# Attention b: three of eight tiles of queries by DRAM in place of four, and three banks in turn for sums and turned tiles

### What is the reference?

```python
S, NH = 1024, 16
c, cp = x @ W_c, x @ W_cp
q = concat([cp @ W_qc, rope(cp @ W_qr)])        # per head 128 + 64
k = concat([c @ W_kc, rope(x @ W_kr)])
scores = einsum('bhqd,bhkd->bhqk', q, k) * scale
scores = where(causal, -inf, scores)
probs = softmax(scores)
attn = einsum('bhqk,bhkd->bhqd', probs, c @ W_v)
out = (attn + io) @ W_o
```

### What does the change do?

The tiles of queries with qt 4 no longer go by DRAM: TensorE turns them too, in two parts (four tiles of keys and one), and ScalarE copies both parts out. In the last pair of heads qt 5 is also turned by TensorE. So 23 units of 64 go by DRAM in place of 32. There are two staging places in place of three. The banks 4, 5 and 6 are used in turn by every turned part and every sum, in the order of TensorE's program, and each use waits for the copy of the use three before. The order of the last pair's tiles, the lag that the model of time gives a unit by DRAM (16 in place of 13), and the round of each sum change with it. `pT_b` grows from 512 to 640 columns a head; units with qt from 5 share the two large places, whichever way they go.

```diff
-    LONG = 4
-    LAST = (7, 6, 0, 5, 1, 4, 2, 3)
-    SLOTS = 3
-    AWAY = 13.0
+    LAST = (0, 7, 1, 6, 2, 5, 4, 3)
+    AWAY, AWAY_LAST = (5, 6, 7), (7, 6)
+    SLOTS, SMALL = 2, 5
+    LAG = 16.0
+    RING = (4, 5, 6)
...
+    def place(self, u):
+        units = self.small if u in self.small else self.large
+        n = units.index(u)
+        return n % 2, units[n - 2] if n >= 2 else None
...
-            here = [self.steps[i - 4][0]] if self.short_sum(i) else []
-            if late and late[0] in ready and not here and (ready[late[0]] <= now or i >= self.NS + 4):
-                here.append(late.pop(0))
-            for u in here:
+            if 4 <= i < self.NS + 4 and not self.is_away[i - 4] and self.steps[i - 4][1] == 1:
+                due.append(self.steps[i - 4][0])
+            u = None
+            for v in due:
+                if v in self.small or not any(x < v for x in late):
+                    u = v
+                    break
+            if u is not None:
+                due.remove(u)
+            elif late and late[0] in ready and (ready[late[0]] <= now or i >= self.NS + 4 or
+                                                any(v in self.large and v > late[0] for v in due)):
+                if not any(v in self.large and v < late[0] for v in due):
+                    u = late.pop(0)
+            if u is not None:
+                self.pv_at[i] = u
                 now += 0.25 * (self.units[u][1] + 1)
...
+        uses = []
+        for r in range(self.rounds):
+            if 2 <= r < self.NS + 2 and not self.is_away[r - 2]:
+                uses += [("turn", self.turned_before[r - 2] + c) for c in range(self.n_ch[r - 2])]
+            if r in self.pv_at:
+                uses.append(("sum", self.pv_at[r]))
+        self.bank = {x: self.RING[n % 3] for n, x in enumerate(uses)}
+        self.before = {x: uses[n - 3] for n, x in enumerate(uses) if n >= 3}
...
+    def ring_free(pe, use):
+        what, n = od.before.get(use, ("none", 0))
+        if what == "turn":
+            pe.wait_ge(s("out"), n + 1)
+        elif what == "sum":
+            pe.wait_ge(s("o_out"), od.pv_of[n])
...
-                if 2 <= i < NS + 2 and not is_long[i - 2]:
-                    n = od.short_before[i - 2]
+                if 2 <= i < NS + 2 and not is_away[i - 2]:
                     pe.wait_ge(s("exp"), i - 1)
-                    if n >= 2:
-                        pe.wait_ge(s("out"), n - 1)
-                    for b in range(qt_of[i - 2] + 1):
-                        ins = pe.transpose(k.ps[:, 4 + n % 2, b * P:(b + 1) * P], probs_of(i - 2, b * P, (b + 1) * P), k.ident[:, :])
-                    ins.then_inc(s("turned"), 1)
+                    for c in range(od.n_ch[i - 2]):
+                        n = od.turned_before[i - 2] + c
+                        ring_free(pe, ("turn", n))
+                        for b in range(4 * c, min(4 * c + 4, qt_of[i - 2] + 1)):
+                            ins = pe.transpose(k.ps[:, od.bank["turn", n], (b % 4) * P:(b % 4 + 1) * P],
+                                               probs_of(i - 2, b * P, (b + 1) * P), k.ident[:, :])
+                        ins.then_inc(s("turned"), 1)
...
-                    if od.pv_of[u] > 1:
-                        pe.wait_ge(s("o_out"), od.pv_of[u] - 1)
+                    ring_free(pe, ("sum", u))
...
-                            ins = pe.matmul(k.ps[KVL * jj:KVL * (jj + 1), 6, 0:P], k.c_tok[:, b, :], p, start=(b == 0), stop=(b == qt))
+                            ins = pe.matmul(k.ps[KVL * jj:KVL * (jj + 1), od.bank["sum", u], 0:P], k.c_tok[:, b, :], p,
+                                            start=(b == 0), stop=(b == qt))
...
-                k.staged = [xs[:, 0:S], xs[:, S:2 * S], sb("staged", [P, S], F32, w)[:, :]]
+                k.staged = [xs[:, 0:S], xs[:, S:2 * S]]
```

More of the change, by code:

```diff
@@ L2056, in __init__ @@
                       for qt in (self.FIRST if g == 0 else self.LAST if g == pairs - 1 else self.MIDDLE)]
+        self.away_units = [u for u, (g, qt) in enumerate(self.units) if qt in (self.AWAY if g < pairs - 1 else self.AWAY_LAST)]
         self.steps = [(u, j) for u in range(len(self.units)) for j in range(2)]
@@ L2059, in __init__ @@
         self.NS = len(self.steps)
-        self.is_long = [qt >= self.LONG for qt in self.qt_of]
+        self.is_away = [u in self.away_units for u, _ in self.steps]
         self.n_ch = [1 if q < 4 else 2 for q in self.qt_of]
         self.first_ch = [sum(self.n_ch[:i]) for i in range(self.NS + 1)]
-        self.short_before = [sum(not x for x in self.is_long[:i]) for i in range(self.NS + 1)]
-        self.long_before = [sum(self.is_long[:i]) for i in range(self.NS + 1)]
-        self.long_units = [u for u, (_, qt) in enumerate(self.units) if qt >= self.LONG]
@@ L2066, in __init__ @@
[L2066 to L2072, removed]
+        self.turned_before = [sum(n for n, x in zip(self.n_ch[:i], self.is_away) if not x) for i in range(self.NS + 1)]
+        self.away_before = [sum(self.is_away[:i]) for i in range(self.NS + 1)]
+        self.small = [u for u, (_, qt) in enumerate(self.units) if qt < self.SMALL]
+        self.large = [u for u, (_, qt) in enumerate(self.units) if qt >= self.SMALL]
@@ L2073, in __init__, with plan @@
+        self.plan()
+    def place(self, u):
+        units = self.small if u in self.small else self.large
+        n = units.index(u)
+        return n % 2, units[n - 2] if n >= 2 else None
+    def plan(self):
+        now, ready, late, due, self.pv_at, done = 0.0, {}, list(self.away_units), [], {}, 0
         i = 0
-        while len(sum(self.pv_at.values(), [])) < len(self.units):
+        while done < len(self.units):
             if i < self.NS:
                 now += 0.2 + 0.23 * (self.qt_of[i] + 1)
-                end.append(now)
@@ L2078, in __init__ @@
                 u, j = self.steps[i]
-                if j == 1:
-                    ready[u] = now + self.AWAY
-            if 2 <= i < self.NS + 2 and not self.is_long[i - 2]:
+                if j == 1 and self.is_away[i]:
+                    ready[u] = now + self.LAG
+            if 2 <= i < self.NS + 2 and not self.is_away[i - 2]:
                 now += 0.12 * (self.qt_of[i - 2] + 1)
-            here = [self.steps[i - 4][0]] if self.short_sum(i) else []
-            if late and late[0] in ready and not here and (ready[late[0]] <= now or i >= self.NS + 4):
-                here.append(late.pop(0))
@@ L2087, in __init__ @@
+            if u is not None:
+                self.pv_at[i] = u
                 now += 0.25 * (self.units[u][1] + 1)
-            if here:
-                self.pv_at[i] = here
+                done += 1
             if i < self.NS and i % 16 in (1, 3, 5, 7):
@@ L2093, in __init__ @@
         self.rounds = i + 1
[L2094 to L2099, removed]
+        order = [self.pv_at[r] for r in sorted(self.pv_at)]
+        self.pv_of = {u: n + 1 for n, u in enumerate(order)}
+        self.pairs_out = [max(self.pv_of[u] for u, (h, _) in enumerate(self.units) if h <= g) for g in range(NH // 2)]
+        uses = []
[6 more added lines that the diff above has]
+        self.before = {x: uses[n - 3] for n, x in enumerate(uses) if n >= 3}
 def attend_b(nc, k, queries):
     s, od = queries.s, queries.order
-    units, steps, qt_of, first_ch, NS, is_long = od.units, od.steps, od.qt_of, od.first_ch, od.NS, od.is_long
+    units, steps, qt_of, first_ch, NS, is_away = od.units, od.steps, od.qt_of, od.first_ch, od.NS, od.is_away
     SLOTS = od.SLOTS
-    slots_per_short = 2
-    long_at = {u: n for n, u in enumerate(od.long_units)}
-    short_at = {u: n for n, u in enumerate(od.short_units)}
+    away_at = {u: n for n, u in enumerate(od.away_units)}
     def scores_of(i):
@@ L2124, in staged, with turned_probs @@
         w = width(u)
-        return k.staged[od.long_before[i] % SLOTS][:, 0:4 * w].rearrange("p (i w) -> p i w", i=4)
+        return k.staged[od.away_before[i] % SLOTS][:, 0:4 * w].rearrange("p (i w) -> p i w", i=4)
     def away(u):
         w = width(u)
-        return k.scratch[long_at[u] % 3, :, 0:8 * w]
+        return k.scratch[away_at[u] % 3, :, 0:8 * w]
     def long_probs(u):
-        return k.pT_long[long_at[u] % 2].rearrange("p (i x) -> p i x", i=4)
+        return k.pT_long[od.place(u)[0]].rearrange("p (i x) -> p i x", i=4)
     def freed(eng, i):
         m = sum(1 for n in range(i) if first_ch[n] < first_ch[i + 1] - 6)
[L2138 to L2141, removed]
+        if od.turned_before[m]:
+            eng.wait_ge(s("turned"), od.turned_before[m])
+        if od.away_before[m]:
+            eng.wait_ge(s("blocks"), od.away_before[m])
+    def turned_probs(u, j, b, n):
+        at, _ = od.place(u)
+        if u in od.small:
+            return k.pT_short[:, at, j, b * P:(b + n) * P]
+        return k.pT_long[at][:, j * S + b * P:j * S + (b + n) * P]
+    def ring_free(pe, use):
[4 more added lines that the diff above has]
```

(64 more changed lines are left out.)

### What did one profiled run look like?

How to read it: one execution, slowest core, us unless ns; L and a number is a source line. 1 busy time by engine, 2 the same in 40 slices (tenths; PEclk the granted TensorE clock), 3 DMA queues, 4 the chain that set the end, 5 groups by cost and what they waited for, 6 DMA issues and landing times. The chain is left out here.

```text
span 762.8 us, 12692 instructions
## 1 busy us (share of the span) xinstructions
PE 632.6 (83%) x4588; PEld 446.5 (59%) x4588; DVE 505.6 (66%) x924; ACT 397.7 (52%) x833; POOL 182.9 (24%) x157
## 2 busy tenths in 40 slices
PE   3999889998678789796698989898888867778886
PEld 2655434333467647574566666666666555567775
DVE  5665878893876864767466666767575763447866
ACT  1556757786279532354345545545454532533784
POOL 4001211121133000172233415251614302223300
PEclk9998989999899999799899989999999985988998
DMA  3000120000290010227866757676767767700001
GB/s 124 1 2 2 39 76 2 3 3 0 60 348 2 7 66 15 84 90 193 206 168 177 194 144 190 184 181 171 196 174 183 192 196 188 197 12 1 1 1 55
DMA packets 64633, 78.73 MB, mean 103 GB/s; under 512 B 5820, under 2 KB 57276, under 8 KB 63932
## 3 DMA queue, kind: packets, MB, share of 16 engines
q1 hardware_dynamic: 62812, 73.41, 35.3%
q10 hardware_dynamic: 1760, 4.52, 2.2%
HBM read 42.92 MB, written 30.41 MB: 96 GB/s over the span
## 5 line engine op out<-in xcount | busy, mean ns | idle before, releaser
L2243 ACT ACTIVATE prob_b<-banks,nmax 128x128 f32<-128x128 f32 (+7 forms) x128 | 94.7, 740 | 92.2 <-DVE nmax L2210 90.9
L2210 DVE TENSOR_REDUCE nmax<-banks 128x1 f32<-128x128 f32 (+7 forms) x128 | 94.7, 741 | 60.4 <-PE banks L2168 60.1
L591 DVE TENSOR_REDUCE nmp<-banks 128x2 f32<-128x1024 f32 (+3 forms) x96 | 87.8, 953 | 21.1 <-PE banks L480 16.9
L2164 PE MATMUL banks<-k_hl,q_hl 128*128 128x512 f32 (+2 forms) x192 | 77.9, 406 | 14.5 <-ACT prob_b L2243 8.4
L687 ACT ACTIVATE pT_a<-banks 128x512 f32<-128x512 f32 (+3 forms) x136 | 58.4, 482 | 29.2 <-PE banks L504 28.3
L2165 PE MATMUL banks<-k_hl,q_hl 128*128 128x512 f32 (+2 forms) x192 | 69.3, 361 | 0.0
L2166 PE MATMUL banks<-k_hl,q_hl 128*128 128x512 f32 (+2 forms) x192 | 69.2, 360 | 0.0
L2236 ACT ACTIVATE pT_b<-banks 128x128 f32<-128x128 f32 (+3 forms) x64 | 27.8, 435 | 79.2 <-PE banks L2176 75.2
L1768 POOL TENSOR_TENSOR qs<-xn,cos 128x512 f32<-128x512 f32 x28 | 35.7, 1276 | 103.2 <-ACT xn L1747 102.9
L2194 PE MATMUL banks<-w_vo,c_tok 128*64 128x128 f32 x440 | 34.3, 318 | 31.3 <-DVE oT_b L2204 17.5
L385 POOL TENSOR_SCALAR_AFFINE_SELECT pT_a<-pT_a 128x512 f32<-128x512 f32 x32 | 22.5, 707 | 151.2 <-ACT pT_a L687 128.4
(11 more groups left out here) (311 smaller groups left out, 1415.6 us busy)
## 6 DMA issues: line engine op xcount, KB each, us to landing
w_vo<-blocks_away SPq DMA_DIRECT2D x28, 256.0 KB, 5.2
pT_long<-blocks_away SPq DMA_DIRECT2D x28, 224.0 KB, 4.5
blocks_away<-x SPq DMA_DIRECT2D x11, 512.0 KB, 3.3
w_vo<-blocks_away SPq DMA_DIRECT2D x28, 192.0 KB, 4.9
pT_long<-blocks_away SPq DMA_DIRECT2D x28, 160.0 KB, 3.6
blocks_away<-x SPq DMA_DIRECT2D x10, 448.0 KB, 4.3
blocks_away<-x SPq DMA_DIRECT2D x11, 384.0 KB, 2.7
qs<-xn ACTq DMA_DIRECT2D x28, 128.0 KB, 4.3
```

The costliest lines, as they stand in the source:

```text
L591: dve.tensor_reduce(k.nmp[:, u % 2, ch, qt % 4, 2 * p:2 * p + 2], max_banks(i)[:, :, 0:n], AX.X, ALU.max, negate=True).then_inc(s("max"), 1)
L2164: pe.matmul(bank, hi, k.k_hi[:, c0:c0 + n], start=True, stop=False)
L2210: dve.tensor_reduce(k.nmax[:, qt_of[i], h:h + 1], scores_of(i), AX.X, ALU.max, negate=True).then_inc(s("max"), 1)
L2243: act.activation(probs_of(i, 0, (qt_of[i] + 1) * P), scores_of(i), ACT.Exp, bias=k.nmax[:, qt_of[i], h:h + 1], accum_out=k.den[:, qt_of[i] ...
```

### How long did it take before?

| | before |
|---|---|
| median of three runs | 764.58 us (764.13 to 764.66) |
| the profiled execution | 764.61 us |
| its span in the trace | 762.8 us |
| mean granted clock of TensorE | 0.932 |
| TensorE busy | 632.6 us (83%) |
| VectorE busy | 505.6 us (66%) |
| ScalarE busy | 397.7 us (52%) |
| moved by DMA | 78.73 MB |

### What was expected?

Attention b was taken as bound by TensorE and what it waits for. Waits 29 us off, turning 15 on, 14 net, less 5 given back: 9 us net, so 755.5 us, range 747 to 764.

### Did it help?

Run time went down by 4.4%.

| | before | after |
|---|---|---|
| median | 764.36 us (760.78 to 764.66, 4 runs) | 730.09 us (727.36 to 730.76, 4 runs) |
| ratio, 95% interval | | 0.9555 (0.9518 to 0.9593) |
| the profiled execution, its span | 764.61, 762.8 us | 730.76, 729.0 us |
| TensorE busy | 632.6 us (83%) | 628.2 us (86%) |
| moved by DMA | 78.73 MB | 66.68 MB |

The change made the kernel 34 us faster, 4.5%, almost four times the 9 us that were forecast. In the two profiled executions 29.4 of the 33.8 us lie inside attention b's steps. The other 4.4 us lie in code that the change doesn't touch (2.8 ahead, 1.6 behind). Attention b's steps began between 313.9 and 319.0 us in the eight profiles of this study, so those 2.8 us are no effect of the change.

The account below looks back on a forecast made before the run.

Parts of the forecast that it names:

- 15 us for the banks: Attention b: a sum finds one of three banks, so about 15 of 18.7 us of waits for VectorE's copy go.
- 14 us for the trip by DRAM: Attention b: fewer bytes by DRAM, lag 16 and the new last pair take about 14 of 20.8 us of DMA waits.
- the next limit: Attention b: freed TensorE meets the exp freeing a score bank or the turned part freeing a ring bank; 5 us given back.
- Its own way to the other side: Banks in turn tie turned parts to VectorE's copies, sums to ScalarE's; waits return, turning stays, near 770 us; slower 0.16.
- VectorE is not the limit and counts only through the waits: Attention b: VectorE loses eighteen block transposes, 15 us, ScalarE gains about as much in copies; both count only through waits.
- 15 us of turning on the path: Attention b: TensorE turns 92 more tiles at 0.18 us each, adding about 15 us on the path.
- a granted clock of 0.64 in the last pair: Last pair's opening with its two largest tiles: TensorE busy only 16.7 of 25 us at a clock of 0.64.

### Why was the prediction wrong?

The direction was right: TensorE waited less in attention b, and the turning that was added cost less than that. The size was wrong, 9 us forecast against 34 measured. Of the two terms that were to bring the gain, 15 us for the banks and 14 us for the trip by DRAM, the first was worth nothing that was measured and the second was far too small.

**A sum finds one of three banks, so 15 of the 18.7 us of waits for VectorE's copy go: this step failed.** The wait went to zero and the time didn't follow. With the three banks put into the old kernel alone it took 766.7 us against 764.4, a ratio of 1.0024 (0.9989 to 1.0059), and with the one sum bank put back into the new kernel 732.7 against 730.1, with intervals that overlap. TensorE met the same late VectorE a few instructions on, at the exp that frees a score bank: in the first of these runs that wait grew by 12.1 us, and the waits for blocks by 7.7. The prediction gave back 5 us for the next limit. Its own way to the other side, that the copy wait returns in new places, is what happened to this term, though at the score banks and at the blocks and not at the three banks in turn. The prediction read the instruction at which TensorE stopped as the cause. The rows show VectorE's list behind it: a subtraction of 1.2 us that took 2.6 to 2.8 us in most middle pairs, a normalization and a maximum.

**VectorE is not the limit and counts only through the waits: true of the averages, and the waits were priced at the wrong place.** VectorE is busy two thirds of the time, but at the end of most pairs it is what TensorE waits for.

**Fewer tiles by DRAM, a lag of 16 and the new last order take 14 of 20.8 us of waits for blocks away: this step failed too, and it made the number too small.** The waits for blocks fell by 17.0 us, close to the forecast, but the worth was not in them. From the old kernel with three banks (766.7 us) to the new one (730.1) these parts gave 36.6 us net of the turning, so 48 to 50 us gross, an estimate with the price of turning below. The lag alone, with three banks and four of eight tiles by DRAM, gave 16 us by the ratios and 20 by the medians, nearly all in the five middle pairs of heads (208.8 to 189.3 us), with the waits for blocks in them almost unchanged (8.7 to 7.5 us). In these pairs the waits for the exp fell by 5.1 us, those for ScalarE's copy of the query products by 4.0 us, TensorE's busy time by 9.5 us with the clock up from 0.97 to 1.00, and VectorE's subtraction ran at 1.23 us every time in place of 1.84 on average.

**15 us of turning on the path: close, a little high, but it did not show.** The same turning done twice for 80 tiles cost 10 to 11 us, so the 92 added tiles cost 11.5 to 13. Yet in all steps of attention b together TensorE was busy 292.9 us after and 293.0 before. It stood at the lower clock for 54 us of these steps before and for 30 us after. Were it busy throughout those 24 us, this is 12 us of work at the full clock, an estimate and an upper bound.

**What the sum left out: the clock.** The prediction quoted a granted clock of 0.64 in the last pair and gave it no price. Before the change TensorE waited 3.8, 3.3 and 3.0 us for blocks there, and behind such waits it ran at 0.50, where a product of a sum took 0.115 us in place of 0.064. In the last pair the change took 8.7 us of waits for blocks away and raised the mean clock from 0.77 to 0.86, in the second pair 5.1 us and from 0.90 to 0.98. The Trainium skill, "TensorE: Matmul & The Clock Gate", section "HAM oscillation — how this bites in real kernels", tells of a matmul kernel whose groups restart at the half clock behind each wait for a DMA. The trace agrees, with 0.50 behind the waits of 3.8 and 3.3 us. A higher clock is not in itself a shorter time: with the three banks alone the last pair had a mean clock of 0.87 in place of 0.77 and took 60.0 us in place of 59.7, with more idle time.

**The sum, added up in the two profiles.** The waits that the prediction named fell by 23.9 us net (18.7 for the copy and 17.0 for blocks off, 11.8 for the exp on), against 24 forecast (15 and 14 off, 5 on). That the total fits is luck, as the runs told above show that its terms do not. The 25 us that were missing are the 15 of turning that did not show as busy time, some 5 us of smaller waits that it did not name, and 4.4 us outside attention b's steps, in code that the change doesn't touch.

**The main cause.** Two parts of the change carry it: the sums of the two largest tiles placed two rounds later in TensorE's program in all pairs but the last, and fewer large tiles by DRAM, with the last pair's order and the two staging places that go with them. With three banks in all four kernels, the medians are 766.7 us with neither, 746.5 with the lag alone, 739.9 with the fewer tiles alone, and 730.1 with both. The lag is worth 16 to 20 us alone and 10 to 12 in addition, the fewer tiles 23 to 27 alone and 16 to 20 in addition. In the profiles the steps of attention b alone took 353.6, 332.8, 329.0 and 321.7 us, which puts the lag in addition at 7 us and the fewer tiles in addition at 11. The fewer tiles work in the last pair (60.0 to 47.9 us) and the middle ones (208.8 to 197.2), the lag in the middle ones, and the second pair needs both (49.9 to 42.5 us). By what way they work in the middle pairs is only partly shown. Either part alone left the waits for blocks there as they were (8.7 us with neither, 7.5 and 9.0), while the waits for the exp fell from 14.8 to 9.7 and 4.1 us, the clock rose from 0.97 to 1.00, and the subtraction no longer met GpSimd's addition. With both, the waits for blocks fell to 0.8 us, those for the exp stood at 12.5 and the clock at 0.98.

**The last pair.** In the old order six steps in a row write to the staging places, and VectorE waited for a write to land: 5.4 us in the kernel before, with three places, and 7.4 us in the new kernel with the old order put back, with two. That kernel took 737.7 us, 8 us more than with the new order. With the lag in the old plan TensorE stood 9.3 us behind this wait, and the lag gained only 1.1 us in the last pair (60.0 to 58.9), though the waits for blocks there fell by 7.8 us.

**What stays open.** The fewer tiles, the new order and the two staging places were not parted from each other in the old plan, so what the new order is worth there is not known. How much of the gain in the middle pairs comes from the clock and how much from VectorE's subtraction no longer meeting GpSimd was not parted either. A plan with the lag and without that meeting in the new kernel wasn't tried.

### What carries over to other kernels?

A wait is named after the instruction at which an engine stops. Before it is priced as removed, follow the engine it waits for through its list, and ask whether the next instruction waits for the same one: with three banks in place of one, 18.7 us of a named wait went and the kernel took as long as before. In a program with a fixed order the place of the instruction that uses a late result is a parameter of its own, and worth trying by itself before data paths are rebuilt: one number, 13 to 16, gave 2%. And an idle gap of 3 us in front of TensorE costs more than 3 us where the granted clock behind it reads 0.50.

### What did the runs show of the hardware that was not expected?

VectorE's subtraction of two SBUF operands of 128x1024 (the low parts of the queries) takes 1.23 us alone and, where GpSimd's addition had begun less than 1 us ahead of it, 2.65 to 3.33 us in the kernels before and after. In the kernel after it began at 543.48 us and took 3.20, beside an addition that began at 543.24:

```profile
543.24 2.35 POOL L1810 TENSOR_TENSOR qs<-qs 64x1024 f32<-64x1024 f32 x1 [8.96 <-issue]
```

GpSimd ended at 545.59 us and VectorE at 546.68, 1.1 us later; in the kernel before GpSimd ended at 563.20 and VectorE at 564.28, again 1.1 us later. So VectorE did nearly nothing until GpSimd was through, and GpSimd's own time (2.35 and 2.37 us) was that of its other additions. Where VectorE came first it is the other way round: beside the subtractions at 466.06 and 583.00 us in the kernel after, of 1.23 and 1.22 us, GpSimd's additions took 2.72 and 3.08 us. The Trainium skill, "SBUF — State Buffer", section "Who interferes with whom", states that a VectorE instruction with two inputs in SBUF contends with a GpSimd instruction that reads SBUF, and that their shared pair of ports is an exclusive lock; the trace agrees, by these two pairs of ends and by the two longer additions.

It was also not expected that this meeting comes and goes with a plan that touches neither instruction: in the five middle pairs the mean of the subtraction was 1.85 us before, 1.23 us with the lag alone as well as with the fewer tiles alone, and 1.82 us with both. The kernel after has the collision back, and its middle pairs (194.2 us) take 4.9 us longer than those of the kernel with the lag alone (189.3 us), which turn 50 tiles fewer on TensorE; the two effects were not parted.
